# A graph-attention layer: ScalarE's f32 copy of the one-hots in two halves around a rectifier

## The edit

The f32 copy of the one-hots was one instruction over 14 chunks, in front of the third group's rectifier. It becomes two over 7 chunks each, one in front of that rectifier and one behind it. Both raise the same semaphore, and TensorE's wait counts two for each item.

```diff
@@ TensorE, step
                 if c:
                     pe.wait_ge(v_msg, done(w, 3))
                     pe.wait_ge(a_den, done(w, 3))
-                    pe.wait_ge(a_m32, done(w, 3))
+                    pe.wait_ge(a_m32, done(w, 3, 2, 2))
                     sums(u)
@@ ScalarE, step
                     act.wait_ge(v_m, done(w, 1))
                     if c:
                         act.wait_ge(pe_agg, done(w, 3))
-                    nc.scalar.activation(m32[:, i], m16[:, (j - 1) % UN].rearrange("p n c -> p c n")[:, 0:CH], ACT.Copy).then_inc(a_m32, 1)
+                    rows = m16[:, (j - 1) % UN].rearrange("p n c -> p c n")
+                    nc.scalar.activation(m32[:, i, 0:CH // 2], rows[:, 0:CH // 2], ACT.Copy).then_inc(a_m32, 1)
                     relu(w, 2)
+                    nc.scalar.activation(m32[:, i, CH // 2:CH], rows[:, CH // 2:CH], ACT.Copy).then_inc(a_m32, 1)
                 if p:
                     act.wait_ge(v_xv, done(w, 0))
                     nc.scalar.activation(xrw[:, n, 0], xv[:], ACT.Copy).then_inc(a_xhi, 1)
```

## The computation

```python
# N = 12500 nodes, E = 200000 edges sorted by dst, D = 128, H = 8 heads of C = 16
h = _layer_norm(x, ln1_w)
xl = (h @ lin_l_w.T + lin_l_b).reshape(n, h_heads, c)
xr = (h @ lin_r_w.T + lin_r_b).reshape(n, h_heads, c)
e = (edge_attr @ lin_edge_w.T).reshape(-1, h_heads, c)
z = jax.nn.leaky_relu(xl[src] + xr[dst] + e, NEG_SLOPE)
logits = jnp.einsum('ehc,hc->eh', z, att)
m = jax.ops.segment_max(logits, dst, num_segments=n)
num = jnp.exp(logits - m[dst])
den = jax.ops.segment_sum(num, dst, num_segments=n)
alpha = num / den[dst]
msg = xl[src] * alpha[..., None]
attn_out = jax.ops.segment_sum(msg, dst, num_segments=n).reshape(n, d) + attn_bias
x = x + attn_out
h2 = _layer_norm(x, ln2_w)
x = x + jax.nn.relu(h2 @ fc_w.T) @ proj_w.T
# and around the layer: out = _layernorm(x_in + layer(x_in), axis=-1)
```

## Baseline

| what | value |
|---|---|
| median of 3 runs | 2177.6 us (2174.39 to 2177.92) |
| the profiled execution: time, span | 2178.34 us, 2176.6 us |
| TensorE busy | 1948.1 us, 90% |
| VectorE busy | 1870.3 us, 86% |
| ScalarE busy | 1484.7 us, 68% |
| GpSimd busy | 1529.6 us, 70% |
| f32 copy of the one-hots (L699), 112 times | 393.2 us, 3511 ns each |
| copies of the transposed one-hots (L711), 224 times | 203.0 us, 906 ns each |
| granted TensorE clock, mean | 0.972 |

### Profiler output for the unedited kernel

How to read it: one execution, slowest core, us unless ns; L and a number is a source line. 1 busy time by engine, 2 the same in 40 slices (tenths; PEclk the granted TensorE clock), 3 DMA queues, 4 the chain that set the end, 5 groups by cost and what they waited for, 6 DMA issues and landing times.

```text
span 2176.6 us, 65487 instructions
## 1 busy us (share of the span) xinstructions
PE 1948.1 (90%) x20917; PEld 1871.7 (86%) x20917; DVE 1870.3 (86%) x5702; ACT 1484.7 (68%) x3684; POOL 1529.6 (70%) x1583
## 2 busy tenths in 40 slices
PE   5648999999999999999999999999999999999996
PEld 4548989998899988999999989999998899988996
DVE  6638988898888989898889898998898888989895
ACT  2325777777777777777777777777777777777774
POOL 1067777777777777777777777777777777777760
PEclk8669999999999999999999999999999999999997
DMA  3433343333333334444343334333333333333430
GB/s 115 138 114 114 118 120 117 119 118 117 117 118 118 116 118 120 122 121 121 120 118 118 117 118 119 117 118 118 119 117 118 117 117 118 118 118 120 124 96 8
DMA packets 156133, 250.93 MB, mean 115 GB/s; under 512 B 51776, under 2 KB 116416, under 8 KB 156096
## 3 DMA queue, kind: packets, MB, share of 16 engines
q1 hardware_dynamic: 105920, 147.62, 22.1%
q0 software_dynamic: 50176, 102.86, 16.4%
HBM read 236.51 MB, written 13.83 MB: 115 GB/s over the span
## 4 chain that ended last, share of the span: by engine, by line
issue 34%; PE 33%; DVE 15%; ACT 14%; DMA 2%; SPq 1%; ACTq 1%; DVEq 0%; POOL 0%; POOLq 0%
PE pag L520 17%; ACT mt L711 5%; PE pmt L514 3%; PE pz L497 3%; DVE zl L845 3%; DVE zl L838 3%; PE pz L499 3%; ACT zr L649 2%; PE pz L506 2%; PE pch L607 2%; DMA px<-x_in 2%; PE pch L555 2%; ACT off L661 2%; DVE scan L865 1%; PE pnd L537 1%
## 5 line engine op out<-in xcount | busy, mean ns | idle before, releaser
L439 POOL DMA_INDIRECT gx<-xl_tab,edg x1568 | 1521.9, 971 | 583.6 <-issue 477.2
L497 PE MATMUL pz<-w_e,ea 128*128 128x128 f32 x3136 | 564.2, 279 | 16.0 <-issue 16.0
L699 ACT ACTIVATE m<-m 128x1792 f32<-128x1792 bf16 x112 | 393.2, 3511 | 141.2 <-PE pag L520 139.7
L497 PEld LDWEIGHTS pz<-w_e,ea 128*128 128x128 f32 x3136 | 452.7, 193 | 16.5 <-issue 16.4
L499 PE MATMUL pz<-gx,ident 128*128 128x128 f32 x2240 | 436.3, 277 | 0.0
L520 PE MATMUL pag<-msg,m 128*128 128x136 f32 x3136 | 388.7, 282 | 2.2 <-DVE msg L1012 2.2
L520 PEld LDWEIGHTS pag<-msg,m 128*128 128x128 f32 x3136 | 375.2, 192 | 2.4 <-DVE msg L1012 2.3
L838 DVE SCALAR_TENSOR_TENSOR zl<-pz,zr 128x512 f32<-128x512 f32 x336 | 198.5, 591 | 179.7 <-ACT zr L649 179.7
L499 PEld LDWEIGHTS pz<-gx,ident 128*128 128x128 f32 x2240 | 343.3, 194 | 0.0
L506 PE MATMUL pz<-xrw,mt 128*128 128x128 bf16 x4704 | 337.2, 220 | 0.0
L506 PEld LDWEIGHTS pz<-xrw,mt 128*128 128x128 bf16 x4704 | 302.7, 98 | 5.4
(11 more groups left out here) (152 smaller groups left out, 3177.0 us busy)
## 6 DMA issues: line engine op xcount, KB each, us to landing
ea<-ea_t_in SPq DMA_DIRECT2D x112, 896.0 KB, 4.7
gx<-xl_tab,edg POOLq DMA_INDIRECT x1568
xq<-x_in SPq DMA_DIRECT2D x112, 64.0 KB
xw<-x_in SPq DMA_DIRECT2D x112, 64.0 KB
out_rows<-ob SPq DMA_DIRECT2D x112, 64.0 KB
px<-x_in SPq DMA_DIRECT2D x33, 192.0 KB, 2.3
xl_tab<-pf SPq DMA_DIRECT2D x33, 192.0 KB, 1.9
drow<-dst_row_in SPq DMA_DIRECT2D x112, 56.0 KB
```

Source lines behind the costliest of these rows:

```text
L439: pool.indirect_dma_start(out=gx[:, j, c, :], out_offset=None, in_=xl_tab, in_offset=bass.IndirectOffsetOnAxis(ap=edg[:, j, 0, c:c + 1], a ...
L497: pe.matmul(pz[:, q % 2, k], ea[:, (j - 1) % 2, (c0 + k) * P:(c0 + k + 1) * P], w_e[:], start=k == 0, stop=False)
L699: nc.scalar.activation(m32[:, i], m16[:, (j - 1) % UN].rearrange("p n c -> p c n")[:, 0:CH], ACT.Copy).then_inc(a_m32, 1)
```

## A guess before measuring

The prediction took a ring of ScalarE, TensorE and VectorE with hardly any slack to bound the kernel. ScalarE's 0.43 us per item over 112 items made 48 us more, giving 2225 us, range 2200 to 2240.

## Timing with the edit

New time over old: 1.0205, so slower.

The changed kernel takes 2220.87 us (median of 4 runs, 2220.36 to 2222.28) against 2176.94 us before: a ratio of 1.0205 with a 95% interval of 1.0191 to 1.0219, so 2% slower, 43.9 us or 0.39 us for each of 112 items. The span of the profiled execution is 2219.1 us.

What follows compares the result with a forecast made beforehand.

Steps and rivals of the forecast that it cites:

- the ring: In the item loop, ScalarE, TensorE and VectorE wait on each other with hardly any slack; lengthening ScalarE's stretch lengthens the item.
- The wait for the third group: On ScalarE before the rectifier: about 0.4 us waiting for the third group's matmuls, formerly hidden under the whole copy.
- VectorE could not keep what the earlier rectifier gives it: VectorE's wait for the rectifier shrinks some 1.1 us, but it soon needs ScalarE's rounding of xv, now behind the second half.
- The start of the rounding of xv: On ScalarE, behind the second half: starts near 1206.92 us instead of 1206.27.
- The normalisation: On ScalarE, first instruction 0.50 us behind the rounding of xv: starts near 1207.42 us instead of 1206.95.
- the growth of ScalarE's stretch: From the f32 copy to the one-hots: 0.4 to 0.5 us later per item, carried into TensorE's wait.
- the 0.18 us for which the normalisation had waited for VectorE: On ScalarE in front of the normalisation: this 0.18 us wait for VectorE was forecast to be gone.
- The rival of a faster time: Ring runs through VectorE's rectifier wait and statistics; 0.18 us saved per item counts: 20 us less, 2157 us; chance 0.10.
- small fixed cost: On ScalarE, for each half of the copy: some 0.08 us on top of about 1.70 us.

## Afterwards

### Why the prediction was right, and where two of its sizes were off

The main cause is that cutting the f32 copy in the middle exposed a wait on ScalarE, on the ring that sets the item. The first half ends 0.40 us before the third group's matmuls let the rectifier start. The whole copy, 3.41 us until the next instruction, had covered all of the 2.3 us until then. With the cut moved to 10 and 4 chunks, and nothing else changed, this wait vanishes and the kernel takes 2165.17 us: faster than the 2178.22 us of the kernel before beside it, where the cut at 7 and 7 takes 2220.87. A second, smaller cause is on TensorE: one instruction more in the wait in front of the sums, worth 12 us. With both halves in front of the rectifier, so that nothing is exposed, the kernel takes 2199.22 us. So of the 44 us some 22 are the order of the halves (the exposed wait less what the earlier rectifier saves), 12 are TensorE's, and some 10 the second instruction on ScalarE.

The prediction gave 2225 us: 0.43 us more for each of 112 items, all of it on ScalarE. Point by point:

- The ring. The prediction said that ScalarE's stretch from the end of the sums to the copy of the transposed one-hots has no slack. It held: TensorE's wait for that copy grew from 0.88 to 1.32 us an item. From there to TensorE's transposition in front of the next sums (L555) the trace has 8.35 us before and 8.34 after, so that delay is passed on whole.
- The wait for the third group was forecast as about 0.4 us; the trace has 0.40.
- That VectorE could not keep what the earlier rectifier gives it was right. Its wait for the rectifier fell by 1.0 us and came back as 1.12 us in front of the instruction that reads the rounded xv. This new wait is large but not the cause. With the second half moved behind the rounding the wait is gone, and the kernel still takes 2226.50 us. VectorE then waits later, for a product of the one-hots.
- The start of the rounding of xv was forecast 4.33 us after the start of the copy, and measured at 4.30. The normalisation was put 0.50 us behind it and follows after 0.40, so the growth of ScalarE's stretch, put at 0.4 to 0.5 us, is 0.33. This term was mis-sized. The prediction took off the 0.18 us for which the normalisation had waited for VectorE, and was left with 0.50. But before, the normalisation started at 1206.95 us, 0.19 us after the instruction ahead of it (below) had ended; now, with nothing to wait for, it starts at 1209.20 us, 0.11 us before that end. Doing away with the wait took 0.29 us off.

```profile
1206.46 0.30 ACT L705 ACTIVATE runf<-runf 112x128 f32<-112x128 f32 x1
...
1209.00 0.31 ACT L707 ACTIVATE runf<-runf 112x128 f32<-112x128 f32 x1
```

- TensorE's wait in front of the sums was left out of the sum. The second half raises the semaphore once more, which gave this wait a count of its own and with it a register instruction of 32 ns, and the weight load of the sums starts 0.19 us after that of the transposition ahead of it instead of 0.07. With only the second half raising the semaphore, TensorE's program is as before and the kernel takes 2208.99 us: 12 us less. With a second semaphore, and a fourth wait in place of the register instruction, the gap is 0.18 us and the time 2220.45 us: either kind of extra instruction costs this.
- The two errors, 0.1 us too much on ScalarE and 0.12 us missed on TensorE, nearly cancel. This is why 2225 us came so close to 2220.87; the total was better than its parts.
- The rival of a faster time, by which the ring runs through VectorE's statistics and only the 0.18 us in front of the normalisation counts, fell. That wait did go, but the stretch around it grew by more. With the cut at 10 and 4 chunks the gain is real: ScalarE waits neither for the third group nor in front of the normalisation, which starts 4.20 us after the copy instead of 4.36, and the kernel is 13 us faster than the one before, although TensorE's extra instruction is still there.

The parts nearly add up. In the mean of 32 items an item grows by 0.32 us on ScalarE and 0.10 us on TensorE, in the time by 43.9 / 112 = 0.39 us. The difference of 0.03 us an item is not explained.

The second instruction has a small fixed cost too: with both halves in front of the rectifier, the rectifier starts 3.50 us after the copy instead of 3.41. The prediction had put this cost at 0.08 us without a row for it; it is 0.09. The Trainium skill, "VectorE: DVE Perf Modes", section "The TRN2 errata — SBUF-src ops pay a fixed extra latency per instruction", says that ScalarE's operations that read SBUF pay a fixed cost for each instruction. The traces agree in kind. Busy times rise from 3511 ns for one copy to 1880 + 1839 ns for two in the changed kernel. As an instruction starts before the one ahead has ended, 0.09 us of these 0.21 us are left to be paid.

### What to carry to other kernels

An engine that only reaches a wait earlier has won nothing. When a long instruction is cut to let a waiting one through, cut it where the other's input becomes ready, as read from the timeline (here 2.3 us into 3.4 us, 10 chunks of 14 and not 7). Look at what stands behind the moved part in the same program before counting another engine's shorter wait as gain. And keep a split from changing the waits of a third engine: when both parts run in order on one engine, the last one alone can raise the semaphore, which was worth 12 us here. No run combined this with the cut at 10 and 4 chunks.

### What the runs showed of the hardware that was not expected

- A wait that the profile shows as 0.18 us on ScalarE cost 0.29 us from start to start. Without it the next instruction started 0.11 us before the end of the one ahead, with it 0.19 us behind that end.
- One more instruction in the wait in front of a matmul, a register instruction or a further semaphore wait alike, moved the first weight load behind it from 0.07 to 0.18 or 0.19 us after the one ahead. In a ring without slack this was worth 12 us in 112 items, 0.1 us each.
- With the whole copy behind the rectifier TensorE stood idle for 3.12 us in front of its second flip, and from 2.2 to 4.2 us behind its end the granted clock was 0.50, the level of 1.2 GHz. Pairs of matmuls took 0.63 us instead of 0.39. The mean granted clock of the run was 0.886 (0.972 before), and the kernel took 2557.20 us where 2402 had been expected. In the changed kernel the same wait is 1.32 us and the granted clock from 400 to 2000 us is 1.00. The Trainium skill, "TensorE: Matmul & The Clock Gate", section "What's actually happening", gives 1.2 GHz as the level of an idle and 2.4 GHz as that of a busy TensorE; these windows agree, with 0.50 behind the idle time and 0.96 in the next 4 us, all of them busy.
